# Attention: the high half of the blocked keys made by ScalarE instead of GpSimd

**Profile.** How to read it: one execution, slowest core, us unless ns; L and a number is a source line. 1 busy time by engine, 2 the same in 40 slices (tenths; PEclk the granted TensorE clock), 3 DMA queues, 4 the chain that set the end, 5 groups by cost and what they waited for, 6 DMA issues and landing times.

```text
span 1764.5 us, 44546 instructions
## 1 busy us (share of the span) xinstructions
PE 1634.9 (93%) x16177; PEld 1354.1 (77%) x16241; DVE 1343.1 (76%) x2669; ACT 827.6 (47%) x1628; POOL 700.8 (40%) x624
## 2 busy tenths in 40 slices
PE   3589997999999999789999999999999999999997
PEld 2457765666667777478888888999999999998886
DVE  2589997999999899689998877555555555555776
ACT  2245554555555455355644655444444444444332
POOL 2386774666667767442215770000000000000576
PEclk9799998999999999789999999999999999999998
DMA  8411020110100000033444763111111111111465
GB/s 218 109 63 46 22 69 21 45 45 22 40 22 20 21 20 20 21 123 108 161 139 152 252 229 127 62 48 48 48 50 51 48 48 48 48 48 48 144 203 177
DMA packets 101206, 142.55 MB, mean 81 GB/s; under 512 B 9720, under 2 KB 87880, under 8 KB 100680
## 3 DMA queue, kind: packets, MB, share of 16 engines
q1 hardware_dynamic: 92632, 119.06, 21.3%
q0 software_dynamic: 7872, 21.51, 3.7%
q10 hardware_dynamic: 592, 0.44, 0.1%
HBM read 87.62 MB, written 53.36 MB: 80 GB/s over the span
## 4 chain that ended last, share of the span: by engine, by line
PE 43%; DVE 9%; issue 2%; DMA 2%; POOL 1%; ACT 0%; POOLq 0%; DVEq 0%; SPq 0%
PE f_y L1446 7%; PE f_y L1447 7%; PE f_ps L1434 7%; PE f_y L1448 7%; PE f_ps L1435 7%; PE f_ps L1436 7%; DVE f_hl L1621 2%; DVE f_hh L1619 1%; PE f_t L1395 1%; DVE top_r L1064 1%; DVE wr L1710 1%; POOL f_arena L1943 1%; DMA f_arena<-y_rows,slot 1%; DMA out_dram<-f_arena 1%; DVE f_arena L1670 1%
## 5 line engine op out<-in xcount | busy, mean ns | idle before, releaser
L771 POOL TENSOR_TENSOR wr<-wr,head_of 128x1312 f16<-128x1312 f16 x130 | 305.5, 2369 | 125.0 <-DVE wr L838 118.3
L1529 ACT ACTIVATE f_hf<-f_ps,b1T_r,scale_r 128x256 f32<-128x256 f32 x384 | 195.7, 560 | 303.8 <-PE f_ps L1436 303.8
L1943 POOL DMA_INDIRECT f_arena<-y_rows,slot x82 | 86.1, 1050 | 607.9 <-DMA y_rows<-f_out 577.6
L1529 ACT ACTIVATE f_hf<-f_ps,b1T_s,scale_s 128x256 f32<-128x256 f32 (+1 forms) x336 | 168.9, 555 | 216.6 <-PE f_ps L1436 142.0
L1434 PE MATMUL f_ps<-f_xh,wr 128*128 128x256 f16 x768 | 209.4, 273 | 0.2 <-issue 0.2
L1448 PE MATMUL f_y<-wr,f_hl 128*128 x768 | 209.4, 273 | 0.0
L1435 PE MATMUL f_ps<-f_xl,wr 128*128 128x256 f16 x768 | 209.4, 273 | 0.0
L1446 PE MATMUL f_y<-wr,f_hh 128*128 x768 | 209.4, 273 | 0.0
L1447 PE MATMUL f_y<-wr,f_hh 128*128 x768 | 209.4, 273 | 0.0
L1436 PE MATMUL f_ps<-f_xh,wr 128*128 128x256 f16 x768 | 209.4, 273 | 0.0
L1446 PE MATMUL f_y<-w2s,f_hh 128*128 128x256 f16 x656 | 180.9, 276 | 8.4 <-DVE f_out L1651 6.2
(11 more groups left out here) (302 smaller groups left out, 3771.7 us busy)
## 6 DMA issues: line engine op xcount, KB each, us to landing
f_arena<-in_L_ffn_W_r_dram SPq DMA_DIRECT2D x64, 512.0 KB, 5.1
slot_rows<-wr SPq DMA_DIRECT2D x16, 784.0 KB, 3.6
f_rows<-slot_rows SPq DMA_DIRECT2D x48, 256.0 KB, 2.7
y_rows<-f_out SPq DMA_DIRECT2D x48, 256.0 KB
wr<-in_L_ffn_W_s_dram SPq DMA_DIRECT2D x16, 512.0 KB, 4.4
wr<-in_txt_dram SPq DMA_DIRECT2D x2, 2048.0 KB, 13.9
part_rows<-f_out SPq DMA_DIRECT2D x15, 256.0 KB
f_arena<-part_rows SPq DMA_DIRECT2D x15, 256.0 KB, 4.2
```

The source lines that it names most:

```text
L771: last = g.tensor_tensor(kbd[q][:, part], qk[q][:, 1, part].unsqueeze(1).to_broadcast([P, HG, SEQ]), head_of[:].unsqueeze(2).to_broadcast( ...
L1529: last = act.activation(hf[p % 2][:, j2, 0:cols], pair[p][:, j2, 0:cols], ACT.Gelu, bias=bias_of(2 * p + j2), scale=scale[:, 1:2])
```

**Old kernel.**

| what | value |
|---|---|
| median of 3 runs (lowest, highest) | 1767.38 us (1763.71, 1768.22) |
| profiled execution: time, span | 1766.29 us, 1764.5 us |
| busy over the span: TensorE, VectorE, ScalarE, GpSimd | 93%, 76%, 47%, 40% |
| busy in 550 to 650 us (attention): TensorE, VectorE, ScalarE, GpSimd | 96.58, 91.89, 55.12, 72.37 us of 100 |
| granted TensorE clock in that stretch | 1.00 |
| L771, GpSimd, blocked keys (x130) | 305.5 us busy, 2369 ns each |
| L724, ScalarE, 128x164 from PSUM (300 to 600 us) | 393 ns each; two in a row take 0.68 us |
| L711, ScalarE, 128x512 and 128x144 (300 to 600 us) | 595 and 288 ns each |

**Task.**

```python
x = layernorm(concat([patches @ W, txt], axis=1))    # 32 batches, 36 + 128 tokens, 256 wide
q, k, v = x @ Wq.T + bq, x @ Wk.T + bk, x @ Wv.T + bv
q, k, v = split(q), split(k), split(v)               # 16 heads of 16
scores = einsum('bhqd,bhkd->bhqk', q, k) / sqrt(16)
attn = softmax(where(causal_mask, scores, NEG), axis=-1)
out = einsum('bhqk,bhkd->bhqd', attn, v)             # then @ Wo.T + bo, residual
...                                                  # then shared and routed experts
```

**Change tried.** ScalarE writes the high half of `kbd`, one activation a head, straight after `qk_high`, with a column of a mask as the scale (one on the partitions of that head, zero elsewhere). GpSimd writes only the low half. TensorE waits for both before the patch scores. The float32 mask is one more GpSimd copy at the start.

```diff
+    T["head_mask"] = sb("head_mask", [P, HG])
...
+                g.wait_ge(S["consts_done"], 3)
+                g.tensor_copy(T["head_mask"][:], head_of[:])
...
                 def patch_scores(s, q):
+                    pe.wait_ge(S["kbd_high"], s + 1)
                     pe.wait_ge(S["kbd_ready"], s + 1)
...
+                def key_blocks(s, q):
+                    act.wait_ge(S["qk_hi"], s + 1)
+                    for h in range(HG):
+                        last = act.activation(kbd[q][:, HI, h, :], qk[q][:, 1, HI, :], ACT.Copy, scale=T["head_mask"][:, h:h + 1])
+                    last.then_inc(S["kbd_high"], 1)
...
                     if live:
                         qk_high(s + 1, (u + 1) % 2)
+                        key_blocks(s + 1, (u + 1) % 2)
                     exp = reached(s, 1) and (live or u == 0)
...
                 qk_high(0, 0)
+                key_blocks(0, 0)
...
                     g.wait_ge(S["qk_lo"], s + 1)
-                    for part in (HI, LO):
+                    for part in (LO,):
                         last = g.tensor_tensor(kbd[q][:, part], ...
```

More of the change, by code:

```diff
@@ L510, in attention @@
         zeros = sb("attn_zeros", [P, ZROWS * D // P])
-        names = ("e_zeroed zeros_ready centred zeroed rest_zeroed shared_in xn_ready xt_done x_hi x_lo x_doubled qk_done qk_hi qk_lo kbd_ready v_done v_hi v_lo "
+        names = ("kbd_high e_zeroed zeros_ready centred zeroed rest_zeroed shared_in xn_ready xt_done x_hi x_lo x_doubled qk_done qk_hi qk_lo kbd_ready v_done v_hi v_lo "
                  "s_done maxed shifted exp_done t_done t_hi t_lo o_done inverted o_ready ot_done ot_hi ot_lo wo_done "
```

**Forecast.** The prediction took attention to be bound by a loop through TensorE, ScalarE and VectorE, not GpSimd. It summed 1767 + 134 (waits) - 16 (weight splits) = 1885 us and predicted 1884 us, range 1850 to 1915.

**Effect.** Change in run time: +8.0%.

The changed kernel takes 1907.22 us (median of 4 runs, 1901.64 to 1915.37) against 1767.8 us for the kernel before in the same comparison: 139 us more, a ratio of 1.0801 with a 95% interval of 1.0782 to 1.0819. The profiled execution has a span of 1899.9 us, 135.4 us more than before.

What follows compares the result with a forecast made beforehand.

Steps and rivals of the forecast that it cites:

- ScalarE's idle time was no slack where the copies were put: In attention, the eight copies stand inside the engine loop, between queries and exponentials, with only small slack to eat.
- the rival that the prediction named: ScalarE, 55% busy, absorbs the copies in idle time while weight splits win 16 us: 1751 us; chance of faster 0.04.
- GpSimd's work was off the path: In attention, GpSimd delivers blocked keys a step ahead, so the 2.37 us a step leaving it win nothing directly.
- The price of the copies, 2.65 us a step: ScalarE in attention: 0.44 us for one 164-column copy, about 0.33 us each in a row, eight taking 2.65 us.
- The slack of 0.69 and 0.42 us: Time between a half's first turned tile being ready and VectorE taking it: 0.69 us in one half, 0.42 in the other.
- The forecast of 4.19 us a batch (1.96 and 2.23): VectorE's hold-up in attention, copies less slack: 1.96 us in one half, 2.23 in the other; TensorE held up too.
- 16 us given back by the weight splits: VectorE's weight splits in attention, freed of GpSimd's second block product beside them: eight may win 2 us each.
- the sum: Whole kernel: 1767 + 134 for the waits - 16 for the weight splits = 1885 us.
- the forecast's 134 for the waits: Attention: VectorE's hold-ups of 1.96 and 2.23 us, passed to TensorE and the next step, over 64 steps: about 134 us.

Runs made afterwards that it cites:

- the relieved kernel: The kernel before with GpSimd's high product left out after the first two steps and made by nobody: 1747.13 us, ratio 0.9893.

**Why the prediction was right in direction and range, and short by 23 us.**

**The main cause of the measured outcome: eight copies on ScalarE, put between the new queries and the exponentials, lengthen a loop through ScalarE, VectorE and TensorE that every one of the 64 steps goes round.** With the same copies moved to the end of ScalarE's step, and nothing else changed, the kernel took 1742.01 us instead of 1907.22.

- *That ScalarE's idle time was no slack where the copies were put.* Right. ScalarE was only 55% busy, yet VectorE, which had not waited for the turned tiles before, waited 1.98 us in one half and 1.95 to 2.1 us in the other. With the copies at the end of the step ScalarE did the same work, and the plain batches took 19.06 us, as with no copies on it at all. So the rival that the prediction named, that ScalarE absorbs the copies in its idle time, failed where they were put (1907 us) and holds for the end of the step (1742 us).
- *That GpSimd's work was off the path, so that taking it away wins nothing directly.* Right. With GpSimd's high product left out of the kernel before and made by nobody, the plain batches took 19.06 or 19.07 us as they had with it.
- *The price of the copies, 2.65 us a step.* Right in size: 2.69 us. The prediction's own 0.44 us for one and 0.33 us for each that follows make 2.75 us, not 2.65. It was scaled from exponentials of 1024 and 576 columns. The Trainium skill, VectorE: DVE Perf Modes, section on the TRN2 errata, gives ScalarE 224 cycles and one a column at 1.2 GHz from SBUF to SBUF, an estimate of 323 ns for 164 columns. By start to start the trace agrees: eight copies take 2.69 us, so that one starts every (2.69 - 0.418) / 7 = 0.325 us. The length of one copy is another thing, 418 ns.
- *The slack of 0.69 and 0.42 us.* Right in the first half: 0.71 us of 2.69 were hidden, and 0.71 of 1.40 when only four heads were copied. In the second half some 0.6 to 0.7 us were hidden rather than 0.42. The forecast of 4.19 us a batch (1.96 and 2.23) stands against 4.26 measured at full clock (23.32 less 19.06).
- *16 us given back by the weight splits.* The mechanism was right: VectorE's splits of the experts' weights fell from 3.3 to 1.28 us, and did so too with GpSimd's second product taken away alone, without VectorE being later. The size was off: that relief took 18 us off the kernel before, of which 13.5 us are batches with splits (eight times 1.6 to 2.2 us) and 4.1 us the one batch in which GpSimd is late after its cross-partition reduction, which the forecast had not looked at. With the copies out of the loop the gain was 23 us; of the other 5, 3.2 lie in the first batch (12.0 us against 15.1), in which the relieved kernel still left the high blocks of the first two steps to GpSimd.
- *The step that failed: the sum took TensorE's clock for granted.* It multiplied 64 steps by a wait and left out what the wait does to the engine that waits. In attention TensorE's busy share fell from 97 to 82 of 100 us, it stood still for some 2.2 us twice a batch, and the granted clock fell from 1.00 to 0.91, with stretches at 1.2 instead of 2.4 GHz. The 20 batches with such a stretch took 24.2 to 26.6 us instead of 23.3. With seven useless matmuls in each of these waits the clock stayed at 1.00, the batches took 23.3 or 23.4 us, and the kernel 1873.62 us. So the half clock cost some 30 to 34 us, and the omitted term is more than the 23 us by which the forecast was short.

The medians close the sum: 1765.2 before, 23 less with the copies out of the way, 132 more for their place in the loop (1742.0 to 1873.6), 34 more for the clock (to 1907.2). The last term is a difference between two comparisons; the traces give 30 us for it. Against the forecast's 134 for the waits and 16 given back, the waits came out 2 us smaller and the gain 7 us larger, and the clock's 34 us, for which the sum had nothing, outweighed both. The result lies inside the range, 1850 to 1915 us, by the width of the range and not by a term of the sum: the prediction names no cause that would lead to 1907. Why the clock stayed down for a short time in some batches (24.2 us, granted clock 0.93) and longer in others (26.5 us, 0.78) was not tried.

**What to carry to other kernels.**

Idle time of an engine is only room where it lies: before moving work onto an engine, find in the timeline what the next consumer of that engine waits for, and put the work behind it. Here the same eight copies a step cost 132 us before the exponentials, and after them the kernel was no slower than with no copies at all (1742.0 us against 1747.1).

A wait that is new on TensorE can cost more than its length, through the clock; look at the granted clock after any change that opens gaps. And an instruction of VectorE that is slow in one stage and fast in another for the same shape is a reason to look at what GpSimd is doing beside it.

**What the runs showed of the hardware that was not expected.**

- TensorE's clock fell in a stage where it was busy for 82 of 100 us and waited for the turned tiles twice a batch, 2.2 to 2.3 us in the mean and 2.5 us at the longest. With only four heads copied it was busy for 91 and the clock was 1.00 in the same stretch. What decides between the two these runs do not tell. The fall came in 20 batches and not in nine others, which did the same work. The Trainium skill, TensorE: Matmul & The Clock Gate, "What's actually happening", says that the clock follows how busy the array has been of late, and the two kernels, 0.91 without filler and 1.00 with it, agree.
- Adding seven matmuls a step to TensorE's wait, 1.67 us of work that nobody reads, made the kernel 33 us faster.
- A VectorE instruction held up by GpSimd shows in the profile as a long instruction and not as idle time: 3.32 us against 1.28.
